# D times x by VectorE instead of TensorE in a state-space layer, and one fill moved ahead of the state term

**Trace summary.** The page is one execution under the profiler, slowest core; times in us unless marked ns, Lnnn a source line. Parts: engine busy times, 40 slices in busy tenths (PEclk is TensorE's granted clock), DMA queues, the critical chain, the costliest instruction groups (busy, mean ns, idle before and its releaser), DMA issues. The chain is left out here.

```text
span 4569.1 us, 55301 instructions
## 1 busy us (share of the span) xinstructions
PE 4018.8 (88%) x19160; PEld 2834.8 (62%) x19160; DVE 2775.0 (61%) x5240; ACT 1690.2 (37%) x2714; POOL 818.3 (18%) x985
## 2 busy tenths in 40 slices
PE   2699999999999999999958999999912999999998
PEld 1466666666666666666635666666511777777776
DVE  5576666776666776666735666666664544555553
ACT  1344444444444444444422222222201444444442
POOL 3111122111121111212110000000011122212221
PEclk9799999999999999999979999999955999999999
DMA  8322222322322322322220111111112455555553
GB/s 315 101 96 87 98 99 89 104 92 84 102 93 85 109 87 89 102 89 94 79 95 7 57 58 58 57 57 57 67 44 61 147 148 135 163 154 153 144 139 83
DMA packets 162511, 454.56 MB, mean 99 GB/s; under 512 B 21784, under 2 KB 24168, under 8 KB 161856
## 3 DMA queue, kind: packets, MB, share of 16 engines
q1 hardware_dynamic: 143824, 402.47, 26.0%
q0 software_dynamic: 18416, 48.55, 5.2%
HBM read 372.00 MB, written 79.44 MB: 99 GB/s over the span
## 5 line engine op out<-in xcount | busy, mean ns | idle before, releaser
L590 PE MATMUL ring<-xnh,wt 128*128 128x512 f32 x1152 | 489.6, 425 | 9.3 <-ACT xnh L737 6.5
L591 PE MATMUL ring<-xnl,wt 128*128 128x512 f32 x1152 | 463.8, 403 | 0.0
L592 PE MATMUL ring<-xnh,wt 128*128 128x512 f32 x1152 | 463.5, 402 | 0.0
L700 PE MATMUL ring<-wcf,yb 128*128 128x512 f32 x1024 | 458.0, 600 | 0.0
L929 DVE SCALAR_TENSOR_TENSOR cv<-raw,cw,cv 128x512 f32<-128x512 f32 x432 | 354.9, 822 | 93.1 <-ACT cv L773 77.6
L969 DVE TENSOR_TENSOR es<-es,gm 128x512 f32<-128x512 f32 x256 | 206.5, 812 | 326.4 <-ACT es L797 326.3
L1847 ACT CAST wdh<-wdr 128x1024 fp32r<-128x1024 f32 x176 | 184.2, 1048 | 471.1 <-PE psD L1832 289.3
L700 PEld LDWEIGHTS ring<-wcf,yb 128*128 128x128 f32 x1024 | 190.8, 191 | 215.9 <-issue 215.9
L1917 DVE TENSOR_TENSOR wdl<-wdr,wdh 128x1024 fp32r<-128x1024 f32 x176 | 215.2, 1224 | 178.2 <-ACT wdh L1847 178.2
L1945 DVE TENSOR_TENSOR al<-av,ah 128x512 fp32r<-128x512 f32 (+1 forms) x176 | 121.8, 692 | 326.1 <-ACT ah L1864 326.1
L590 PEld LDWEIGHTS ring<-xnh,wt 128*128 128x128 f32 x1152 | 224.7, 195 | 113.8 <-issue 50.5
(11 more groups left out here) (309 smaller groups left out, 8102.6 us busy)
## 6 DMA issues: line engine op xcount, KB each, us to landing
wt<-win_split SPq DMA_DIRECT2D x288, 512.0 KB, 3.3
wdr<-in_w_down SPq DMA_DIRECT2D x176, 512.0 KB, 3.9
wur<-in_w_up SPq DMA_DIRECT2D x32, 682.5 KB, 5.3
rows<-xrow SPq DMA_DIRECT2D x64, 272.0 KB, 2.1
gx<-in_x_ch SPq DMA_DIRECT2D x8, 2048.0 KB, 14.3
xc<-in_x_ch SPq DMA_DIRECT2D x16, 1024.0 KB, 5.2
xres<-in_x_tok SPq DMA_DIRECT2D x64, 256.0 KB, 3.7
tokens<-xres SPq DMA_DIRECT2D x64, 256.0 KB, 2.0
```

Source lines behind the costliest of these rows:

```text
L590: nc.tensor.matmul(out[:, :], wt[:, s, 0, q], xnh[:, i, :], start=(i == 0), stop=False)
L591: nc.tensor.matmul(out[:, :], wt[:, s, 0, q], xnl[:, i, :], start=False, stop=False)
L592: mm = nc.tensor.matmul(out[:, :], wt[:, s, 1, q], xnh[:, i, :], start=False, stop=(i == KC - 1))
L700: mm = nc.tensor.matmul(out[:, :], yb[:, d, :], wcf[:, d, :], start=(d == 0), stop=(d == NZ - 1))
```

**Old kernel.**

| | before |
|---|---|
| time, median of 3 | 4570.49 us |
| profiled execution: its own time | 4570.91 us |
| profiled execution: span | 4569.1 us |
| granted clock of TensorE, mean of the span | 0.941 |
| TensorE (PE) busy | 4018.8 us, 88% |
| VectorE (DVE) busy | 2775.0 us, 61% |
| ScalarE (ACT) busy | 1690.2 us, 37% |

**Computes.**

```python
def step(h, inp):
    xt, dtt, Bt, Ct = inp
    dA = jnp.exp(dtt * A)
    h = h * dA[..., None, None] + jnp.einsum('bh,bhp,bs->bhps', dtt, xt, Bt)
    y = jnp.einsum('bhps,bs->bhp', h, Ct)
    return (h, y)
...
_, ys = lax.scan(step, h0, xs)
y = ys.transpose(1, 0, 2, 3) + D[None, None, :, None] * xh      # D times x
y = y.reshape(Bb, Ltok, D_INNER)                                # 1024 wide
y = y * jax.nn.silu(z)
y = y * lax.rsqrt(jnp.mean(y * y, -1, keepdims=True) + EPS) * rms_w
out = jnp.einsum('bld,cd->blc', y, out_proj_w)
```

**Modification.** The stage `dx` leaves TensorE's list. VectorE gets a stage of that name right behind `Oyg`: one tensor_tensor over 128x1024 elements that multiplies x (in SBUF) by D, spread along the row, and writes the product into the accumulator in PSUM. The state term then adds onto what VectorE wrote, and so waits for that stage too. The diagonal matrices and the eight operations that made them are gone. Ahead of the walk, two matmuls write the accumulator's two banks once. In TensorE's list the second fill, F2, moves from behind the state term to ahead of it, where `dx` had been.

```diff
-        ddiag = sb("ddiag", [P, NZ, P])
+        dcol = sb("dcol", [P, NZ])
+        y_init = sem("y_init")
...
-                    for d in range(NZ):
-                        nc.vector.tensor_scalar(ddiag[:, d, :], ident[:, :], dcol[:, d:d + 1], None, ALU.mult)
...
-        PE_ORDER = "e0 xa xb e1 gb a0 F1 a1 dx yo F2 d0 a2 Oss Oout d1 a3 F3 d2 st F4 d3 F5".split()
+        PE_ORDER = "e0 xa xb e1 gb a0 F1 a1 F2 yo d0 a2 Oss Oout d1 a3 F3 d2 st F4 d3 F5".split()
...
-        DVE_ORDER = "Oyg xa xb gb ce a0 F0 a1 F1 a2 F2 Orv a3 Ores F3 sa F4".split()
+        DVE_ORDER = "Oyg dx xa xb gb ce a0 F0 a1 F1 a2 F2 Orv a3 Ores F3 sa F4".split()
...
-        dveB = Count(sem("dve_b"), per_chunk("xa", "wa", "xb", "wb", "gm", "bt", "ce", "m0", "m1", "m2", "m3"))
+        dveB = Count(sem("dve_b"), per_chunk("dx", "xa", "wa", "xb", "wb", "gm", "bt", "ce", "m0", "m1", "m2", "m3"))
...
-                    if s == "dx":
-                        prev(dveO, pe, t, "yg", c)
-                        for d in range(NZ):
-                            mm = nc.tensor.matmul(psY[:, d * P:(d + 1) * P], ddiag[:, d, :], xs[:, p, d, tok], start=(d % 4 == 0), stop=False, skip_group_check=True)
                     if s == "yo":
                         dveB.wait(pe, t, f"ce_{c}")
                         actB.wait(pe, t, f"bd1_{c}")
+                        dveB.wait(pe, t, f"dx_{c}")
...
+                for i in range(2):
+                    mm = nc.tensor.matmul(psY[:, i * 512:(i + 1) * 512], ones[:, :], wcf[:, 0, :], start=True, stop=True)
+                mm.then_inc(y_init, 1)
                 walk(pe, PE_ORDER, PE_FILL, stage_a, stage_z, stage_b, stage_o)
...
+                    if s == "dx":
+                        if mode == FIRST and c == 0:
+                            v.wait_ge(y_init, 1)
+                        prev(dveO, v, t, "yg", c)
+                        if c == 0:
+                            dveA.wait(v, t, f"s{NZ-1}")
+                        tok = slice(c * P, (c + 1) * P)
+                        dveB.inc(nc.vector.tensor_tensor(psY[:, :].rearrange("p (d i) -> p d i", d=NZ), xs[:, p, :, tok], dcol[:, :].unsqueeze(2).to_broadcast([P, NZ, P]), ALU.mult), f"dx_{c}")
```

More of the change, by code:

```diff
@@ L107, in first_layer @@
             bnv = sb0("bnv", [P, KC])
-            dcol = sb0("dcol", [P, NZ])
             rmsw = sb0("rmsw", [P, DIN // P])
@@ L328, in first_layer @@
                     units.append(("O", f"{s[1:]}_{(c - 1) % CH}"))
-                elif s not in ("dx", "yo", "d0", "d1", "d2", "d3"):
+                elif s not in ("yo", "d0", "d1", "d2", "d3"):
                     units.append(("B", f"{s}_{c}"))
```

**Forecast.** The prediction took TensorE, busy 1852 of 1940 us in the first layer, as the bound. Gains of 1.9 (chunk 0), 1.2 (chunk 1) and 1.0 us (chunks 2 and 3) made 66 us in 16 blocks: 4505 us, range 4462 to 4555.

**Outcome.** Change in run time: +0.24%.

The changed kernel takes 4580.23 us, the median of 14 runs (4574.73 to 4582.91); the kernel before took 4568.96 us beside it. The ratio is 1.0024, with a 95% interval from 1.0015 to 1.0032: slower by about 11 us, where 66 us of gain were forecast.

The account below looks back on a forecast made before the run.

Parts of the forecast that it names:

- The eight matmuls hold TensorE for 1.89 us per chunk, 121 us in all, on the engine that bounds.: First layer, each 128-token chunk: removing the D-times-x matmuls frees 1.89 us of TensorE, 121 us over 16 blocks of four chunks.
- The pass takes about 1.22 us.: VectorE, each chunk: the added 128x1024 pass takes about the 1.22 us of the gating pass reading the same accumulator.
- Chunk 0 keeps 1.9 us, since VectorE has room there.: Chunk 0 of each block: VectorE is busy only 4.05 of 15 us, so the full 1.9 us is gained.
- In chunk 1 the fill runs in the wait for ce, a gain of 1.2 us.: Chunk 1: ce comes 1.2 us later, but the fill of about 2.4 us replaces D times x; gain near 1.2 us.
- VectorE becomes the limit in chunks 2 and 3; of 3.8 us, 1.0 us is kept.: Chunks 2 and 3: VectorE, busy 11.86 of 12 us in chunk 2, becomes the limit; 1.0 of 3.8 us gained for both.
- the sum: Per block: 1.9 + 1.2 + 1.0 = 4.1 us gained, 66 us in 16 blocks, giving 4505 us.
- The way in which it was to end slower: VectorE's chain paces chunks 1 to 3, losing 59 us; chunk 0 gains 30 us; about 4600 us; chance of slower 0.11.
- A longer wait could hold the granted clock down.: Chunk 1: a longer wait could keep TensorE's granted clock down longer, already 0.88 in that stretch; no time given.

**Why the prediction was wrong.**

The main cause: over three of a block's four chunks the waits for VectorE's in-order list, and not TensorE's own work, set the pace. So the matmuls taken from TensorE were worth about 30 of their 121 us, and the pass put on VectorE cost about 75 us. With the fill moved and the matmuls still on TensorE the kernel took 4538.57 us, against 4572.34 us before, on the same chip; with D times x left out on both engines it took 4508.89 us. So the moved fill gives 34 us and the matmuls' removal 30 us. The changed kernel, ratio 1.0024, stands 11 us above the kernel before, so the pass costs about 75 us, beside the 79 us that 64 x 1.233 us make. 75 - 34 - 30 = 11. The terms hold in this order only: with the fill left in its old place, the pass and the removed matmuls together cost 64 us.

Not all of the 75 us is VectorE's time. When TensorE was given useless matmuls in its waits (23 and 14 of them per block), the granted clock of the span rose from 0.931 to 0.941 in the kernel with the pass and from 0.933 to 0.939 in the one without D times x on either engine. The first took 4563.41 us and the second 4516.15: there the pass cost 47 us. In chunks 2 and 3 it was then paid in full (2.44 us per block for two passes of 1.233 us), in chunk 1 with 0.54 us. The other 28 us came with TensorE's new idle time and its lower clock; how they divide between the two is not shown.

Point by point:

- "The eight matmuls hold TensorE for 1.89 us per chunk, 121 us in all, on the engine that bounds." The 1.89 us are right, the rest is not. That TensorE was busy for 1852 of 1940 us did not make it the bound in every chunk: without these matmuls TensorE's list reached its waits for VectorE earlier. Chunks 1 to 3 took 87.34 us of a block with the matmuls and 88.05 us without (no pass in either), and 87.39 us without them when useless work kept the clock up. The matmuls were worth about 30 us, a quarter of 121.
- "The pass takes about 1.22 us." Right: 1.233 us.
- "Chunk 0 keeps 1.9 us, since VectorE has room there." Right in kind: chunk 0 became 2.99 us shorter in the changed kernel. Part of this is clock: over that chunk of one block the granted clock went from 0.93 to 1.00, and in the changed kernel with useless work in chunks 1 and 3, where chunk 0 of a block showed 0.92, it gained only 1.49 us.
- "In chunk 1 the fill runs in the wait for ce, a gain of 1.2 us." Failed: chunk 1 became 0.37 us longer. The fill's transposes write into ring banks (PSUM banks that TensorE's results take in turn) that VectorE's scalings of x still read. With the matmuls still on TensorE this did no harm, the fill took 2.03 us inside the wait and the chunk gained 2.03 us. With the pass ahead of the scalings and the matmuls gone, TensorE first waited 2.78 us for a bank, and then the fill took 4.02 us and the state term 2.98 us, at a lower clock. Most of that wait comes from TensorE arriving earlier and not from the pass: without D times x on either engine TensorE idled 29.98 - 27.92 = 2.06 us in chunk 1 of a block, with the pass 32.11 - 29.25 = 2.86 us. The prediction looked at what the state term waits for and not at what the fill itself waits for.
- "VectorE becomes the limit in chunks 2 and 3; of 3.8 us, 1.0 us is kept." This step failed worst: the two chunks became 3.25 us longer, a miss of 4.2 us per block out of the 4.7 by which the sum was off. Over the two chunks together VectorE did not become the limit, it was the limit before, although TensorE had no idle time in chunk 2 (busy for 32.54 of 32.54 us). With the fill moved and nothing of D times x on either engine chunk 2 took 0.9 us less than with the matmuls, and chunk 3 took 1.1 us more: the two took 58.04 us, with the matmuls 57.84. VectorE was busy for 28.13 of 32.54 us in chunk 2 and 22.84 of 26.12 us in chunk 3 of a block, and its idle time there, 7.7 us, was 7.7 us without the matmuls too. With the pass it was 7.8 us in such a block: VectorE's busy time rose by 2.6 us and the two chunks by 2.7. As the mean of 14 blocks they took 61.26 us with the pass, and 60.34 with TensorE kept at useless work as well.
- The way in which it was to end slower, each of chunks 1 to 3 losing 1.22 us, 59 us in all, and chunk 0 alone gaining 30 us, was the right mechanism: these chunks lost 3.62 us per block, 58 us in 16 blocks, and chunk 0 gained 48 us. That 58 comes so near to 59 is luck: the chunks lost 0.37, 0.89 and 2.36 us and not 1.22 each, the moved fill's gain is in the sum, and so is the clock's loss. This way was given as the outsider; it should have been the sum.
- "A longer wait could hold the granted clock down." Right. The clock of the layer fell from 0.98 to 0.96. With TensorE kept at useless work in the waits of chunks 1 and 3 the changed kernel came to a ratio of 0.9993 instead of 1.0024, some 14 us better, although each block held 5.4 us more work. That removes the loss; it does not bring the forecast gain, since the pass still cost 47 us there.
- The pass stands ahead of the scalings of x and of `ce`. Another place, the one that was tried, did not save the forecast: with the pass behind `ce` the kernel took 4591.82 us, ratio 1.0044. The waits for ring banks shrank, and the state term waited for the pass instead; chunks 1 to 3 took 1.08 us less of a block, and chunk 0, at a lower clock, 1.60 more.

What stays open is how much the clock is worth in all: what was won by it in chunks 1 and 3 was partly lost again in chunk 0, and no run held it up throughout. Nor is it shown which link holds chunk 1. VectorE is busy there for only 16.76 of 32.59 us of a block of the kernel before, and its list waits for ScalarE in turn (`es`, `cv`); no run made either of them faster.

**What to carry to other kernels.**

An engine that is busy 95% of a layer need not be the one that sets the pace in each stretch of it: before work is moved off it, ask of each chunk whether its next wait ends sooner, and enter the removed time only where it does (here one chunk in four). Even a chunk in which the engine never idles can give nothing: chunk 2 took 0.9 us less without the matmuls, and chunk 3 as much more. Work put onto an in-order engine that others wait for costs its full length in every stretch where that engine's chain ends last (here 2.44 us for two passes of 1.233 us in chunks 2 and 3); another place in the list mostly moved the wait. When a fill is moved ahead of a wait, look up which buffers the fill itself writes and who still reads them; tried alone, the moved fill was the better half of this change, 34 us.

**What the runs showed of the hardware.**

The f32 product of 128x1024 elements, x from SBUF and a value spread along the row, written into PSUM, takes 1233 ns at the median. The Trainium skill, page "VectorE: DVE Perf Modes", section "The TRN2 errata — SBUF-src ops pay a fixed extra latency per instruction", has a formula for an f32 tensor_tensor add, (N + 151) / 0.96 ns; an estimate by it for N = 1024 is 1224 ns. The trace agrees within 1%, here for a product with an operand that is spread and a result in PSUM.

Taking work from TensorE lowered its clock. With the moved fill alone the granted clock was 0.944 over the span of the profiled execution; with the eight matmuls per chunk taken out as well, and nothing put on VectorE, it was 0.933. In the changed kernel, after the new wait of 2.78 us in chunk 1 the transposes ran at the lower of the two levels, 1.2 GHz, and took 4.02 us, where 2.03 us was measured for the same sixteen records at 2.4 GHz. The busy time of the changed kernel over these transposes and the state term shows a granted clock of 0.56, and 0.59 over the fill of chunk 3:

```profile
1054.70:1061.40 6.70, 6.62 (x32) 6.12 (x32) 5.52 (x8) 3.97 (x7) 4.21 (x4) 0.56 0.00 0
1124.77:1128.90 4.13, 4.13 (x13) 3.30 (x12) 4.03 (x5) 0.00 (x0) 0.76 (x1) 0.59 0.00 0
```

The Trainium skill, page "TensorE: Matmul & The Clock Gate", section "HAM oscillation — how this bites in real kernels", describes short bursts of matmuls that start at the lower clock after every wait, there a wait for a transfer of about 3 to 5 us. The trace agrees in kind: the 4.02 us above follow a wait of 2.78 us for VectorE, shorter than those.

Work without any use, put into TensorE's waits, made the changed kernel about 14 us faster (ratio 0.9993 instead of 1.0024). In the kernel without D times x it did not help (0.9891 instead of 0.9864).
